# A decoder layer on one core: x rounded behind the last query slot, and another order of loads and cross-attention work in the first batch

## The diff under test

The rounding of x for batch b + 1 takes its turn in batch b, at 11.6 on Scalar and 11.7 on Pool; for batch 0 it is a turn of its own. In the first batch the loads of q0 and k are issued ahead of the context's second half; energies 0 and 1 are made ahead of `cross 1`, energies 2 and 3 behind slot q1; exponentials 0 and 1 stand ahead of slot q0 on Scalar, transposes 1 to 3 one head later; piece q1 is rounded on Vector instead of Pool, at -0.95 instead of -1.6; one matmul on idle rows instead of two opens the kernel; 14 columns of zeros stand before the context's columns.

```diff
@@ constants and tables
+CROSS = 2 * D + 16
-    "act": {"x": -2.5, "slot": 0, "exp": 0.75, ...
+    "act": {"next x": 11.6, "slot": 0, "exp": 0.75, ...
-    "pool": {"x": -2.45, "slot": 0, "normalise": 0.5, ...
+    "pool": {"next x": 11.7, "slot": 0, "normalise": 0.5, ...
 PIECE_NAMES = ["q0", "k", "q1", "q2", "v", "q3", "o0", "o1", "o2", "o3"]
-PIECE_AT = dict(zip(PIECE_NAMES, (-2.1, -2.05, -1.6, 2.2, 3.1, 5.4, 6.6, 8.1, 10.1, 12.1)))
-POOL_PIECES = ["q1"]
+PIECE_AT = dict(zip(PIECE_NAMES, (-2.1, -2.05, -0.95, 2.2, 3.1, 5.4, 6.6, 8.1, 10.1, 12.1)))
 ONCE_AT = {
-    "pe": {"cross 0": -2.6, "cross 1": -2.4, "energy 0": -2.3, "energy 1": -2.25, "energy 2": -2.2,
-           "energy 3": -0.7, "attT 0": 1.2, "attT 1": 2.2, "attT 2": 3.3, "attT 3": 4.2},
-    "act": {"cross 0": -2.6, "cross 1": -2.4, "e_exp 0": -0.95, "e_exp 1": -0.7, "e_exp 2": -0.3, "e_exp 3": 0.8,
-            "attT 0": 1.4, "attT 1": 2.4, "attT 2": 3.5, "attT 3": 4.4},
-    "dve": {"cross 0": -2.6, "cross 1": -2.4, "e_top 0": -1.9, "e_top 1": -1.85, "e_top 2": -1.3, "e_top 3": -0.6,
-            "e_rsum 0": -0.65, "e_rsum 1": -0.45, "e_rsum 2": 0.3, "e_rsum 3": 1.3},
-    "pool": {"e_norm 0": -0.4, "e_norm 1": 0.9, "e_norm 2": 1.9, "e_norm 3": 2.9},
+    "pe": {"cross 0": -2.6, "cross 1": -2.4, "energy 0": -2.55, "energy 1": -2.5, "energy 2": -0.72, "energy 3": -0.71,
+           "attT 0": -0.7, "attT 1": 3.2, "attT 2": 4.2, "attT 3": 5.2},
+    "act": {"cross 0": -2.6, "x": -2.5, "cross 1": -2.4, "e_exp 0": -1.3, "e_exp 1": -1.28, "attT 0": -0.65,
+            "e_exp 3": -0.3, "e_exp 2": 0.85, "attT 1": 3.4, "attT 2": 4.4, "attT 3": 5.4},
+    "dve": {"cross 0": -2.6, "cross 1": -2.4, "e_top 0": -1.9, "e_top 1": -1.85, "e_top 2": -0.7, "e_top 3": -0.6,
+            "e_rsum 0": -1.3, "e_rsum 1": -0.9, "e_rsum 3": 0.3, "e_rsum 2": 1.3},
+    "pool": {"x": -2.45, "e_norm 0": -1.3, "e_norm 1": -0.9, "e_norm 2": 1.9, "e_norm 3": 2.9},
@@ loads
-            tokens_0 = 2 * D + 2 + HALF
+            tokens_0 = CROSS + HALF
             sp.dma_start(cross_sb[:, 0:tokens_0], cross_in[:, 0:tokens_0]).then_inc(ld_cross[0], 16)
             sp.dma_start(xraw[:].rearrange("p k t -> p (k t)"), xt[0]).then_inc(ld_xt, 16)
-            sp.dma_start(cross_sb[:, tokens_0:], cross_in[:, tokens_0:]).then_inc(ld_cross[1], 16)
             for n in range(4):
                 sp.dma_start(stage_view(n), PIECES[n][0]).then_inc(ld_stage[n % 4], 16)
                 if n == 1:
+                    sp.dma_start(cross_sb[:, tokens_0:], cross_in[:, tokens_0:]).then_inc(ld_cross[1], 16)
                     sp.dma_start(tables[:, 0:2 * T + 2 * W], tables_c).then_inc(ld_tables, 16)
@@ PE
-            keep_busy(2)
+            keep_busy(1)
@@ Scalar; Pool's x_low and its loop alike
-            def split_x(b, _):
+            def split_x(b):
                 e.wait_ge(ld_xt, 16 * (b + 1))
-                if not (isinstance(b, int) and b == 0):
-                    e.wait_ge(projected, NSLOT * b - len(LATE))
                 nc.scalar.copy(xT_hi[:], xraw[:]).then_inc(x_hi_done, 1)
...
-            doers = {"x": split_x, ...
+            doers = {"next x": lambda b, _: split_x(b + 1), ...
             take_turn("act", 0, (0, "once"), doers)
-            with e.Fori(1, B) as b:
+            with e.Fori(1, B - 1) as b:
                 take_turn("act", b, (0, 1), doers)
+            take_turn("act", B - 1, (0, 1), dict(doers, **{"next x": lambda b, _: None}))
```

More of the change, by code:

```diff
@@ L106 @@
            "out1": 11},
-    "act": {"x": -2.5, "slot": 0, "exp": 0.75, "probs_hi": 3, "heads_hi0": 7.25, "heads_hi1": 9.25,
+    "act": {"next x": 11.6, "slot": 0, "exp": 0.75, "probs_hi": 3, "heads_hi0": 7.25, "heads_hi1": 9.25,
             "normed 1": 25.2, "normed 2": 28.95},
@@ L110 @@
             "residual": 22.75, "moments 1": 23, "moments 2": 26.75},
-    "pool": {"x": -2.45, "slot": 0, "normalise": 0.5, "norm 1": 22.75, "norm 2": 26.75, "keep": 28.75},
+    "pool": {"next x": 11.7, "slot": 0, "normalise": 0.5, "norm 1": 22.75, "norm 2": 26.75, "keep": 28.75},
 }
@@ L117 @@
 PIECE_NAMES = ["q0", "k", "q1", "q2", "v", "q3", "o0", "o1", "o2", "o3"]
-PIECE_AT = dict(zip(PIECE_NAMES, (-2.1, -2.05, -1.6, 2.2, 3.1, 5.4, 6.6, 8.1, 10.1, 12.1)))
-POOL_PIECES = ["q1"]
-DVE_PIECES = [name for name in PIECE_NAMES if name not in POOL_PIECES]
-PIECES_OF = {"act": PIECE_NAMES, "dve": DVE_PIECES, "pool": POOL_PIECES, "pe": []}
+PIECE_AT = dict(zip(PIECE_NAMES, (-2.1, -2.05, -0.95, 2.2, 3.1, 5.4, 6.6, 8.1, 10.1, 12.1)))
 ONCE_AT = {
-    "pe": {"cross 0": -2.6, "cross 1": -2.4, "energy 0": -2.3, "energy 1": -2.25, "energy 2": -2.2,
-           "energy 3": -0.7, "attT 0": 1.2, "attT 1": 2.2, "attT 2": 3.3, "attT 3": 4.2},
-    "act": {"cross 0": -2.6, "cross 1": -2.4, "e_exp 0": -0.95, "e_exp 1": -0.7, "e_exp 2": -0.3, "e_exp 3": 0.8,
-            "attT 0": 1.4, "attT 1": 2.4, "attT 2": 3.5, "attT 3": 4.4},
-    "dve": {"cross 0": -2.6, "cross 1": -2.4, "e_top 0": -1.9, "e_top 1": -1.85, "e_top 2": -1.3, "e_top 3": -0.6,
-            "e_rsum 0": -0.65, "e_rsum 1": -0.45, "e_rsum 2": 0.3, "e_rsum 3": 1.3},
-    "pool": {"e_norm 0": -0.4, "e_norm 1": 0.9, "e_norm 2": 1.9, "e_norm 3": 2.9},
[4 rows of a table added]
+    "dve": {"cross 0": -2.6, "cross 1": -2.4, "e_top 0": -1.9, "e_top 1": -1.85, "e_top 2": -0.7, "e_top 3": -0.6,
+            "e_rsum 0": -1.3, "e_rsum 1": -0.9, "e_rsum 3": 0.3, "e_rsum 2": 1.3},
+    "pool": {"x": -2.45, "e_norm 0": -1.3, "e_norm 1": -0.9, "e_norm 2": 1.9, "e_norm 3": 2.9},
 }
@@ L138, in window_order @@
             events += [(SLOT_AT[s] + lag + LATER.get(engine, {}).get(s, 0), work, s) for s in SLOTS if engine != "pool" or s in ROPES]
-        elif work in ("residual", "keep", "x") or " " in work:
+        elif work in ("residual", "keep") or " " in work:
             events.append((lag, work, 0))
@@ L147, in window_order @@
     turns += [(at, "once", name, 0) for name, at in ONCE_AT[engine].items()]
-    turns += [(PIECE_AT[name], "once", "piece", PIECE_NAMES.index(name)) for name in PIECES_OF[engine]]
+    if engine in ("act", "dve"):
+        turns += [(PIECE_AT[name], "once", "piece", PIECE_NAMES.index(name)) for name in PIECE_NAMES]
     return [(window, work, of) for _, window, work, of in sorted(turns, key=lambda e: e[0])]
@@ L389, in decoder_layer @@
         cross = ExitStack()
-        cross_sb = sb("cross_sb", [P, 2 * D + 2 + N], F32, cross)
+        cross_sb = sb("cross_sb", [P, CROSS + N], F32, cross)
         xwT = cross_sb[:, 0:2 * D].rearrange("p (a d) -> p a d", a=2)
-        xb_cols, ctxT = cross_sb[:, 2 * D:2 * D + 2], cross_sb[:, 2 * D + 2:2 * D + 2 + N]
+        xb_cols, ctxT = cross_sb[:, 2 * D:2 * D + 2], cross_sb[:, CROSS:CROSS + N]
         xqT = sb("xqT", [P, N], F32, cross)
@@ L437, in decoder_layer @@
         ld_stage = [sem(f"ld_stage{i}") for i in range(4)]
-        w_hi, w_lo, w_lo_pool = sem("w_hi"), sem("w_lo"), sem("w_lo_pool")
+        w_hi, w_lo = sem("w_hi"), sem("w_lo")
         projected, emptied = sem("projected"), sem("emptied")
@@ L485, in piece_low @@
         def piece_low(e, name):
[L487 to L490, removed]
+            e.wait_ge(w_lo, PIECE_NAMES.index(name) + 1)
         def stage_view(n):
@@ L1000, in slot @@
                 if kind == "y":
-                    e.wait_ge(w_lo, len(DVE_PIECES))
-                    e.wait_ge(w_lo_pool, len(POOL_PIECES))
+                    e.wait_ge(w_lo, len(PIECES))
                     e.sem_inc(act_passed, 1)
@@ L1057, in once @@
             def once(work, of):
-                if work == "piece":
+                if work == "x":
+                    split_x(0)
+                elif work == "piece":
                     piece(of)
@@ L1080, in _ @@
                 e.sem_inc(s, 1)
-            doers = {"x": split_x, "slot": slot, "exp": softmax_exp, "probs_hi": probs_hi, "once": once,
+            doers = {"next x": lambda b, _: split_x(b + 1), "slot": slot, "exp": softmax_exp, "probs_hi": probs_hi, "once": once,
                      "heads_hi0": lambda b, g: heads_hi(b, g, 0), "heads_hi1": lambda b, g: heads_hi(b, g, 1),
@@ L1557, in layer_norm, with x_low @@
                 assert done[0] == NEWTON_STEPS
-            def x_low(b, _):
+            def x_low(b):
                 e.wait_ge(x_hi_done, b + 1)
@@ L1563, in once @@
             def once(work, of):
[L1564 to L1567, removed]
+                if work == "x":
+                    x_low(0)
                     return
@@ L1577, in _ @@
                 e.sem_inc(s, AHEAD)
-            doers = {"x": x_low, "once": once, "slot": slot, "normalise": normalise, "keep": keep, "norm 1": lambda b, _: layer_norm(b, 0),
+            doers = {"next x": lambda b, _: x_low(b + 1), "once": once, "slot": slot, "normalise": normalise, "keep": keep, "norm 1": lambda b, _: layer_norm(b, 0),
                      "norm 2": lambda b, _: layer_norm(b, 1)}
             take_turn("pool", 0, (0, "once"), doers)
-            with e.Fori(1, B) as b:
```

(6 more changed lines are left out.)

## The program it belongs to

```python
# B, T, C = 4, 256, 256; H, HK, D = 16, 4, 128; windows of W = 128 keys; ctx_1024 is (4, 256, 128)
x = layernorm(x + attention(x, q_kernel, k_kernel, v_kernel, out_kernel))   # rotated q and k, windowed softmax
q, k = ctx @ Wq.T + bq, ctx @ Wk.T + bk
energy = q @ k.T                                                            # 256 x 256 for each batch
x = layernorm(x + x @ softmax(energy))
x = layernorm(x + mixture_of_experts(x))                                    # 2 shared, 16 routed, best 4
```

## Baseline

| | before |
|---|---|
| median of 3 runs | 422.54 us (422.09 to 426.46) |
| profiled execution, its own time | 425.6 us |
| its span | 423.6 us |
| PE busy | 391.8 us, 93% |
| Vector / Scalar / Pool busy | 277.4 / 266.2 / 189.9 us |
| chain that ended last | PE 77%, ACT 6%, DVE 5%, POOL 4%, issue 4%, DMA 2% |

### One profiled run, no edit

The page is one execution under the profiler, slowest core; times in us unless marked ns, Lnnn a source line. Parts: engine busy times, 40 slices in busy tenths (PEclk is TensorE's granted clock), DMA queues, the critical chain, the costliest instruction groups (busy, mean ns, idle before and its releaser), DMA issues.

```text
span 423.6 us, 8304 instructions
## 1 busy us (share of the span) xinstructions
PE 391.8 (93%) x2528; PEld 352.5 (83%) x2528; DVE 277.4 (65%) x777; ACT 266.2 (63%) x661; POOL 189.9 (45%) x327
## 2 busy tenths in 40 slices
PE   8856997999995999995999998999999999999995
PEld 4846896998885998885998887888988998988995
DVE  2964895586783786782686785776567645744445
ACT  4874995676764776763676668466685744443443
POOL 1566475355565454564455565578776500000000
PEclk9995998899999999998899999999999999999999
DMA  8603410000000000000000029522223221342321
GB/s 252 226 2 100 136 39 27 1 2 2 1 2 26 0 0 0 0 0 0 0 0 0 0 90 354 177 95 94 73 96 91 84 80 50 101 141 88 96 70 50
DMA packets 18723, 27.99 MB, mean 66 GB/s; under 512 B 2166, under 2 KB 9832, under 8 KB 18696
## 3 DMA queue, kind: packets, MB, share of 16 engines
q1 hardware_dynamic: 18696, 27.65, 19.7%
HBM read 26.53 MB, written 1.11 MB: 65 GB/s over the span
## 4 chain that ended last, share of the span: by engine, by line
PE 77%; ACT 6%; DVE 5%; POOL 4%; issue 4%; DMA 2%; SPq 1%; ACTq 0%; DVEq 0%; POOLq 0%
PE bank L645 21%; PE bank L646 21%; PE bank L647 21%; PE bank L771 5%; PE bank L782 4%; PE bank L770 3%; DMA stage<-in_wq 2%; PE bank L743 2%; ACT probs L1022 1%; POOL nprobs L1512 1%; ACT probs L1020 1%; PE bank L737 1%; POOL xT_lo L1561 1%; POOL e_exp L1572 1%; ACT swapped L1014 1%
## 5 line engine op out<-in xcount | busy, mean ns | idle before, releaser
L947 ACT ACTIVATE hid<-bank,small_sb 128x512 f32<-128x512 f32 x48 | 33.0, 687 | 56.1 <-PE bank L647 47.5
L1168 DVE TENSOR_TENSOR hid<-hid,gate_rows 128x512 f32<-128x512 f32 (+1 forms) x44 | 31.9, 724 | 48.1 <-ACT hid L947 47.9
L1511 POOL TENSOR_SCALAR nprobs<-probs,rsums 128x128 f32<-128x128 f32 x64 | 24.7, 386 | 84.8 <-DVE rsums L1287 61.7
L646 PE MATMUL bank<-w_lo,hid_hi 128*128 128x256 f32 (+1 forms) x200 | 56.3, 282 | 0.0
L1013 ACT COPY swapped<-bank 64x512 f32<-64x512 f32 x40 | 23.3, 583 | 47.0 <-PE bank L647 46.7
L645 PE MATMUL bank<-xT_hi,wq_hi 128*128 128x256 f32 x128 | 40.4, 315 | 13.3 <-POOL xT_lo L1561 12.3
L1503 POOL TENSOR_TENSOR queryT<-by_cos,by_sin 128x512 f32<-128x512 f32 x32 | 41.1, 1284 | 10.4 <-DVE by_sin L1271 9.4
L1280 DVE CUSTOM_DVE_ANT_0 scores<-bank,tables 128x128 f32<-128x128 f32 x64 | 18.1, 284 | 35.5 <-PE bank L771 33.7
L771 PE MATMUL bank<-keyT,queryT 128*128 128x256 f32 x128 | 40.5, 400 | 0.0
L1151 DVE TENSOR_TENSOR hid_lo<-hid,hid_hi 128x512 fp32r<-128x512 f32 x48 | 36.1, 753 | 5.4 <-ACT hid_hi L968 5.4
L647 PE MATMUL bank<-x2T_hi,w_lo 128*128 128x512 f32 (+1 forms) x100 | 39.6, 396 | 0.0
(11 more groups left out here) (161 smaller groups left out, 1262.2 us busy)
## 6 DMA issues: line engine op xcount, KB each, us to landing
w_raw<-in_w SPq DMA_DIRECT2D x4, 1024.0 KB, 12.4
gate_rows<-gates_d SPq DMA_DIRECT2D x16, 256.0 KB, 3.1
stage<-in_wq SPq DMA_DIRECT2D x4, 512.0 KB, 7.7
stage<-in_wo SPq DMA_DIRECT2D x4, 512.0 KB, 3.9
gate_rows<-gates_d SPq DMA_DIRECT2D x8, 224.0 KB, 3.2
w_raw<-in_w SPq DMA_DIRECT2D x2, 768.0 KB, 8.0
gate_rows<-gates_d SPq DMA_DIRECT2D x8, 192.0 KB, 2.7
gate_rows<-gates_d SPq DMA_DIRECT2D x8, 160.0 KB, 2.5
```

The costliest lines, as they stand in the source:

```text
L646: nc.tensor.matmul(o, sh, ml, start=False, stop=False, **kw)
L947: nc.scalar.activation(hid[:, u % 2, :], z_bank[u % 3][:], ACT.Relu, bias=b1_cols[:, i % NC:i % NC + 1]).then_inc(relu_done, 1)
L1168: nc.vector.tensor_tensor(own, own, gate_rows[rows, i % 3, :], ALU.mult).then_inc(gated, 1)
L1511: nc.gpsimd.tensor_scalar(nprobs[:, u, 0:W], probs[:, u, 0:W], rsums[:, u, 0:1], 1.0, ALU.mult, ALU.mult)
```

## A guess before measuring

The prediction took TensorE, busy for 93% of the span, to bound the kernel. It summed 422.5 - 10.5 (boundaries) + 1.5 (first batch) = 413.5 us, between 408.0 and 418.3.

## Timing with the edit

Faster: a run takes 4.3% less time than it did.

The changed kernel takes 406.00 us (median of 10 runs, 405.18 to 407.73); the kernel before takes 424.68 us beside it (median of 10 runs, 420.74 to 426.90). The ratio is 0.957, with a 95% interval of 0.953 to 0.961: faster by 4.3%. The forecast was 413.5 us, with a range from 408.0 to 418.3; the direction was right, the gain was about twice what was forecast.

The account below looks back on a forecast made before the run.

Parts of the forecast that it names:

- what the wait was and that it would go: Batch boundaries: q0 waits for `xT_lo` behind the normalising of head 13, 12.3 us together; most of it was to go.
- The discount to 10.5 us: Batch boundaries: 10.5 of the 12.3 us won, the rest coming back as small waits for emptied banks.
- the boundary term: Three batch boundaries: rounding x behind q7 takes away 10.5 of the 12.3 us that TensorE waits for `xT_lo`.
- the first batch: First batch rearranged: first score 5 to 8 us later, later waits shrink by about as much; put at 1.5 us lost.
- The rival that was named: First score 8 us later, nothing won back; boundary waits move to next softmax step, give 5 us: 425.5 us; no own chance.

## Review

### Why the prediction was right in direction and half the size

**The cause of the gain.** The kernel became 18.7 us faster because x of the next batch is now rounded before the batch boundary, and the rest of the change had no effect that could be told from none: with the move of x alone the kernel took 406.5 us against 425.4, with everything else of the change and x left where it was 423.6 us. Each of the three boundaries lost twice before: TensorE stood still for 4.1 us on average (12.3 us in all), and then the granted clock was at 1.2 GHz for 3.4 to 6.8 us (17.1 us in all), in which the matmuls that had been waiting ran at half speed. Together that is 19.7 us in the two profiled executions, against 18.7 us between the medians.

**Right: what the wait was and that it would go.** The prediction said that `xT_lo`, Pool's part of the rounding of x, came late because Pool takes the normalising of head 13 first, and that the slots, scores and turns at the boundary need nothing of head 13. The trace shows this order, and with the move alone TensorE's waits for `xT_lo` fell from 12.3 to 0.2 us. The discount to 10.5 us, for small waits that were to come back, was too careful by 1.6 us: with the move alone TensorE is busy for 6.00 of the 6.00 us around the first boundary.

**The step that failed: the boundary term.** The prediction priced the boundary at "10.5 of the 12.3 us", that is by the idle time alone. It measured 19.7 us. Of the 9.2 us that it fell short, 1.8 us are the discount and 7.4 us are the clock. The page of before showed the low clock: digits 8 behind the first and the third boundary, and in the stretch from 72 to 128 us, with TensorE full, the clock was 0.95. The prediction counted that stretch as full (55.62 of 56.00 us busy) and had no term for what the clock would give back. That the low clock is caused by the wait is shown by an edit of the kernel before: when the wait was filled with 13 matmuls whose product is thrown away, and ended no sooner, the clock stayed at 2.4 GHz and the stretch with the three boundaries took 7.2 us less (the whole kernel 420.35 against 425.44 us). An execution of the changed kernel with x left where it was, which had all of the waits but kept its clock at the first of the three boundaries, took 3.4 us less over the same stretch than the kernel before. The Trainium skill, on the page "TensorE: Matmul & The Clock Gate", Part 1, says of the clock that "the default state is throttled, and activity releases the throttle"; the traces agree, with 0.50 behind each of the three waits before and 1.00 once they are filled or gone, though behind one wait of 3.0 us of that last execution the clock stayed at 1.00.

**Right in the parts, off in the sum: the first batch.** The prediction put two of Vector's instructions at the start, the key projection of the context's second half (`xkT`) and the remainder of q0's weights (`wq_lo`), 2.5 us later; both came 3.0 us later (12.34 and 13.13 us instead of 9.34 and 10.14). It put the first score 5 to 8 us later; it came 5.3 us later (25.33 instead of 20.07 us). It said that the later waits shrink by about as much; the wait for normalised energies shrank from 8.2 to 1.8 us, TensorE was busy for 13.59 instead of 10.21 of the 18 us from 22 to 40, and in the profiled execution of the changed kernel all was won back by head 5. The sum was forecast at 1.5 us lost and read as 0.35 us won there. With this part of the change alone the kernel took 423.6 against 425.4 us, a ratio of 0.997 with an interval of 0.993 to 1.001, which cannot be told from nothing, and does not hold a loss of 1.5 us; but its profiled execution had head 12 of the first batch 2.3 us later than before, so the reading of 0.35 us is partly luck. What the prediction also left out here is the clock: the rearranged batch had a low stretch at the start that the old one did not have, and about 10 us at half speed in all, as before. Within the first batch it was not tried which of the moves loses and which wins.

**The rival that was named** (the first score 8 us late with nothing won back, and boundary waits that only move on) did not come about in either half: the first batch's part alone did not slow the kernel, and with the move of x alone only 0.2 us of the boundary waits were left.

### What to carry to other kernels

Price a wait of TensorE by the idle time and by the clock behind it: look at the granted clock in steps of 2 us in the stretch after the wait, where "busy 100%" at 0.50 hides half of the work. When an engine with turns in fixed order prepares the next batch's operands, give that turn its place right behind the last reader of the buffers, not at the first point where they are needed; the softmax of one head in between cost 3.0 to 4.6 us at every boundary here. And where a wait can't be removed, matmuls without a use in a bank that is about to be overwritten can be worth more than they cost: here 39 of them saved 5 us.

### What the runs showed of the hardware that was not expected

A wait of the same kind doesn't always cost the clock. In the kernel before the lower clock lasted for 6.8, 3.4 and 6.8 us behind the three boundaries; with the first batch rearranged and x as before, the first boundary had the same wait of 3.0 us and kept 1.00, and the other two had the lower clock for 3.4 and 6.7 us. So a single profile gives the clock's share of a boundary only to some 3 us. It shows in the times too: among the 13 runs of the kernel before, the two with the lowest mean clock (0.963) had spans of 425.2 and 425.4 us, and the two with the highest (0.977) had 420.6 and 420.8 us.

The clock fell in the first batch of every kernel too, and this loss is still there. Before, it fell in the wait of 4.0 us for normalised energies and was 0.81 from 22 to 40 us and 0.83 from 40 to 50 us, 10.2 us at half speed. After, it was 0.83 from 12 to 22 us, 0.87 from 22 to 40 us and 0.89 from 40 to 50 us, 10.3 us: it fell right behind the wait of 2.1 us for `wq_lo`, and again at the end of the wait of 2.2 us near 34 us. So waits shorter than those at the boundaries came with the low clock as well. With the same first batch but x as before, the wait of 2.1 us for `wq_lo` did not lower it (1.00 from 14 to 18 us).
